# Embedding of a vision transformer: 8 groups of 112-row tiles become 7 groups of 128-row tiles

## What was changed

The embedding has 7 groups instead of 8. A group holds two patch rows of all 64 images, so its tiles have 128 rows, ordered by image and patch row, and there are 98 tiles instead of 112. Positions and bias now differ from group to group: VectorE adds them once in a table of 14 partitions, the table is written to DRAM, and SyncE reads each group's two patch rows back, broadcast to the 64 images, into one of two slots. The loops are written out instead of counted by a register. In the normalising stage an image's tokens are ordered by group, patch column and patch row; the maxima of q, k and v are taken over 28 tokens (29 in the first group) of 16 images at a time instead of all 197 tokens of 2 images; GpSimd lays the rows of ones; and VectorE's maxima of the weights come ahead of the wait for ScalarE. The copy of attention's output reads its source in the new order.

```diff
-PB = 8
-ROWS = PB * SIDE
-NG = B // PB
+PB = 16
+NG = SIDE // 2
+ROWS = 2 * B
...
-        x = I["x"].rearrange("b c (hp r) w -> b hp c (r w)", r=PATCH)
-        h_dst = p.hD[:, 1:, :].rearrange("b (hp wp) d -> b hp (wp d)", hp=SIDE)
+        x = I["x"].rearrange("b c (g e r) w -> g c b e (r w)", g=NG, r=PATCH)
+        h_dst = p.hD[:, 1:, :].rearrange("b (g e wp) d -> g b e (wp d)", g=NG, wp=SIDE)
...
-                        sp.dma_start(x_tile[:, slot, ch].rearrange("p r w -> p (r w)"),
-                                     x[bass.ds(g * PB, PB), :, ch, :]).then_inc(x_in[slot], 16)
+                        sp.dma_start(x_tile[:, g % 2, ch].rearrange("p r w -> p (r w)"), x[g, ch]).then_inc(x_in[g % 2], 16)
+
+                def positions(g):
+                    rows = p.posD[2 * SIDE * g:2 * SIDE * (g + 1), :].rearrange("(o e w) d -> o e (w d)", o=1, e=2)
+                    sp.dma_start(posb[:, g % 2].rearrange("p w d -> p (w d)"),
+                                 rows.broadcast_to([B, 2, SIDE * D])).then_inc(pos_in[g % 2], 16)
+                load(0)
+                sp.wait_ge(tab_out, 16)
+                positions(0)
                 sp.wait_ge(x_in[0], 48)
+                load(1)
+                positions(1)
+                for g in range(NG):
+                    sp.wait_ge(xs_ready, SIDE * (g + 1))
+                    if g + 2 < NG:
+                        load(g + 2)
+                    sp.wait_ge(h_ready, SIDE * (g + 1))
+                    if g + 2 < NG:
+                        positions(g + 2)
+                    sp.dma_start(h_dst[g], p.h[:, SIDE * g:SIDE * (g + 1), :].rearrange("p a d -> p (a d)")).then_inc(h_out, 16)
...
-                for b in range(PB):
-                    act.dma_start(posb[b * SIDE:(b + 1) * SIDE],
-                                  pos[1:, :].rearrange("(hp wp) d -> hp wp d", hp=SIDE)).then_inc(pos_in, 16)
+                act.dma_start(table, pos[1:, :].rearrange("(hp wp) d -> hp wp d", hp=SIDE)).then_inc(tab_in, 16)
...
+                act.wait_ge(tab_s, 1)
+                act.dma_start(p.posD[:].rearrange("(hp wp) d -> hp wp d", hp=SIDE), table).then_inc(tab_out, 16)
...
-                    pool.tensor_tensor(posb[:], posb[:], bias[:].rearrange("p (o d) -> p o d", o=1)
-                                       .broadcast_to([ROWS, SIDE, D]), ALU.add).then_inc(pos_s, 1)
-                    pool.tensor_tensor(p.cls[:], p.cls[:], crow[:], ALU.add).then_inc(pos_s, 1)
...
-                        last = nc.tensor.transpose(tp[w % 2][:, k // 3, (k % 3) * ROWS:(k % 3 + 1) * ROWS],
-                                                   src, p.idf[0:ROWS, 0:ROWS])
+                        last = nc.tensor.transpose(tp[t % 2][:, k // 3, (k % 3) * ROWS:(k % 3 + 1) * ROWS],
+                                                   xs[:, t % 2, k * 128:(k + 1) * 128], p.idf[:])
...
+                dve.wait_ge(tab_in, 32)
+                dve.tensor_tensor(table, table, bias[:].rearrange("p (o d) -> p o d", o=1).broadcast_to([2 * NG, SIDE, D]),
+                                  ALU.add).then_inc(tab_s, 1)
+                dve.wait_ge(cls_in, 32)
+                dve.tensor_tensor(p.cls[:], p.cls[:], crow[:], ALU.add).then_inc(cls_s, 1)
+                for g in range(NG):
+                    dve.wait_ge(pos_in[g % 2], 16 * (g // 2) + 16)
...
+        def columns(g):
+            return (1 + 2 * SIDE * g, 2 * SIDE) if g else (0, 2 * SIDE + 1)
...
+            @block.gpsimd
+            def _(pool):
+                pool.memset(x1[D1:KB], 1.0).then_inc(ones_ok, 1)
+                pool.wait_ge(ones_ok, 1)
...
-                        o = pq[0:chunk(j), 2 * (d % 2) + k, 0:2 * SEQ]
-                        cols = bass.ds((PAIRS * g + q) * 2 * SEQ, 2 * SEQ)
-                        nc.tensor.matmul(o, cw0[:, m], p.x0f[:, cols], start=True, stop=False)
-                        last = nc.tensor.matmul(o, cw1[:, m], p.x1f[:, cols], start=False, stop=True)
+                        o = pq[0:chunk(j), 2 * (d % 2) + k, 0:PB * n].rearrange("p (b x) -> p b x", b=PB)
+                        images = slice(PB * q, PB * (q + 1))
+                        nc.tensor.matmul(o, cw0[:, m], x0[:, images, first:first + n], start=True, stop=False)
+                        last = nc.tensor.matmul(o, cw1[:, m], x1[:, images, first:first + n], start=False, stop=True)
...
-                link(dve.memset(x1[D1:KB], 1.0))
...
-                        to = dst[0:rows, bass.ds(g * PB, PB), 1 + 2 * SIDE * w2:1 + 2 * SIDE * (w2 + 1)]
-                        ins = dve.tensor_scalar(to.rearrange("p b (u hp) -> p u b hp", u=2),
-                                                src.rearrange("p u (b hp) -> p u b hp", b=PB), MAGIC, MAGIC, ALU.add, ALU.subtract)
+                        first = 1 + 2 * SIDE * g + 4 * w2
+                        ins = dve.tensor_scalar(dst[0:rows, :, first:first + 4].rearrange("p b (u e) -> p b u e", e=2),
+                                                src.rearrange("p u (b e) -> p b u e", e=2), MAGIC, MAGIC, ALU.add, ALU.subtract)
...
-                        dve.tensor_scalar(o[:, bass.ds(first + 1, SEQ - 1)].rearrange("p (hp wp) -> p hp wp", wp=SIDE),
-                                          src[:, 1:SEQ].rearrange("p (wp hp) -> p hp wp", hp=SIDE), less, None,
+                        dve.tensor_scalar(o[:, bass.ds(first + 1, SEQ - 1)].rearrange("p (g e wp) -> p g e wp", e=2, wp=SIDE),
+                                          src[:, 1:SEQ].rearrange("p (g wp e) -> p g e wp", e=2, wp=SIDE), less, None,
                                           ALU.subtract).then_inc(o_out, 1)
```

More of the change, by code:

```diff
@@ L266, in embed @@
         w_tok = p.sb("w_tok", [128, KCH, D], F32, c)
-        posb = p.sb("posb", [ROWS, SIDE, D], F32, c)
-        bias = p.sb("tok_bias", [ROWS, D], F32, c)
+        posb = p.sb("posb", [ROWS, 2, SIDE, D], F32, c)
+        table = posb[0:2 * NG, 1]
+        bias = p.sb("tok_bias", [2 * NG, D], F32, c)
         xs = p.sb("x_patches", [ROWS, 2, KCH * 128], F32, c)
@@ L284, in _, with load @@
             def _(sp):
-                def load(g, slot):
+                def load(g):
                     for ch in range(C_IMG):
-                        sp.dma_start(x_tile[:, slot, ch].rearrange("p r w -> p (r w)"),
-                                     x[bass.ds(g * PB, PB), :, ch, :]).then_inc(x_in[slot], 16)
-                load(0, 0)
-                sp.wait_ge(x_in[0], 48)
[L291 to L304, removed]
+                        sp.dma_start(x_tile[:, g % 2, ch].rearrange("p r w -> p (r w)"), x[g, ch]).then_inc(x_in[g % 2], 16)
[6 more added lines that the diff above has]
+                positions(0)
+                sp.wait_ge(x_in[0], 48)
+                load(1)
[8 more added lines that the diff above has]
+                    sp.dma_start(h_dst[g], p.h[:, SIDE * g:SIDE * (g + 1), :].rearrange("p a d -> p (a d)")).then_inc(h_out, 16)
                 sp.wait_ge(h_out, 16 * NG)
@@ L314, in _ @@
[L314 to L325, removed]
@@ L329, in _ @@
+                act.wait_ge(cls_s, 1)
+                act.dma_start(p.hD[:, 0, :], p.cls[0:B, :]).then_inc(cls_out, 16)
+                for t in range(NG * SIDE):
+                    act.wait_ge(tp_done, t + 1)
+                    need(act, mm_done, t - 1)
+                    nc.scalar.copy(xt[:, t % 2, :].rearrange("p (a n) -> p a n", a=2),
+                                   tp[t % 2][:, :, 0:3 * ROWS]).then_inc(xt_ready, 1)
                 act.wait_ge(cls_out, 16)
+                act.wait_ge(tab_out, 16)
@@ L341, in _, with transposes @@
                           allow_small_or_imprecise_dtypes=True).then_inc(id_s, 1)
-                def tables():
-                    pool.wait_ge(pos_in, 16 * (PB + 3))
-                    pool.tensor_tensor(posb[:], posb[:], bias[:].rearrange("p (o d) -> p o d", o=1)
-                                       .broadcast_to([ROWS, SIDE, D]), ALU.add).then_inc(pos_s, 1)
-                    pool.tensor_tensor(p.cls[:], p.cls[:], crow[:], ALU.add).then_inc(pos_s, 1)
[L349 to L361, removed]
+                for g in range(NG):
+                    s = g % 2
+                    pool.wait_ge(x_in[s], 48 * (g // 2) + 48)
+                    for w in range(SIDE):
+                        need(pool, tp_done, SIDE * g + w - 1)
+                        src = x_tile[:, s, :, :, w * PATCH:(w + 1) * PATCH].rearrange("p c r w -> p (c r) w")
+                        pool.tensor_scalar(xs[:, w % 2, :].rearrange("p (f w) -> p f w", w=PATCH), src, 1.0, 0.0,
+                                           ALU.mult, ALU.add).then_inc(xs_ready, 1)
             @block.tensor
             def _(pe):
-                def transposes(i, s, w):
-                    t = 28 * i + 14 * s + w
+                def transposes(t):
                     pe.wait_ge(xs_ready, t + 1)
@@ L379, in products @@
                     for k in range(KCH):
```

(137 more changed lines are left out.)

37 lines of the change are left out of this document (14 added, 23 removed).

## The computation

```python
B, C, H, W_IMG, P, D = (64, 3, 224, 224, 16, 192)
N_PATCH = H // P * (W_IMG // P)          # 196
SEQ = N_PATCH + 1

def _patchify(x):
    b = x.shape[0]
    hp, wp = (H // P, W_IMG // P)
    x = x.reshape(b, C, hp, P, wp, P)
    x = x.transpose(0, 2, 4, 1, 3, 5)
    return x.reshape(b, hp * wp, C * P * P)

tokens = jnp.einsum('bnf,fd->bnd', _patchify(x), W) + b
cls = jnp.broadcast_to(class_token, (B, 1, D))
h = jnp.concatenate([cls, tokens], axis=1) + pos_table[None, :, :]

# attention: fake_quant scales by the largest absolute value of the tensor
y = fake_quant(_layernorm(h))
qkv = jnp.einsum('bnc,oc->bno', y, fake_quant(w_qkv)) + b_qkv
attn = jax.nn.softmax(jnp.einsum('bhnd,bhmd->bhnm', fake_quant(q), fake_quant(k)) * scale)
out = jnp.einsum('bhnm,bhmd->bhnd', fake_quant(attn), fake_quant(v))
h = h + jnp.einsum('bnc,oc->bno', fake_quant(out), fake_quant(w_proj)) + b_proj
h = h + ffn(_layernorm(h))
```

## Baseline

| what | value |
|---|---|
| time, median of 3 | 2109.23 us (2109.01 to 2110.04) |
| the profiled execution's own time | 2105.84 us |
| span of the profile | 2104.1 us |
| TensorE busy (matmul) | 1513.8 us, 72% |
| VectorE busy | 1461.4 us, 69% |
| ScalarE busy | 1389.2 us, 66% |
| GpSimd busy | 1173.1 us, 56% |
| embedding, first copy of pixels | 41.3 us |
| embedding, last product begins | 326.6 us (a group of 24 product instructions) |
| first operation of the normalising stage on SyncE | 339.3 us |

### Profiler output for the unedited kernel

How to read it: one execution, slowest core, us unless ns; L and a number is a source line. 1 busy time by engine, 2 the same in 40 slices (tenths; PEclk the granted TensorE clock), 3 DMA queues, 4 the chain that set the end, 5 groups by cost and what they waited for, 6 DMA issues and landing times. The chain is left out here.

```text
span 2104.1 us, 51848 instructions
## 1 busy us (share of the span) xinstructions
PE 1513.8 (72%) x12472; PEld 1017.3 (48%) x12473; DVE 1461.4 (69%) x3645; ACT 1389.2 (66%) x3984; POOL 1173.1 (56%) x1918
## 2 busy tenths in 40 slices
PE   1999993885565565565378988688882999995653
PEld 1999992441111111111134444355541988884552
DVE  0555556897777777777556666788886777774996
ACT  0222221452999999999689998577762766664885
POOL 2333330004666666666255554277776788885897
PEclk9999996796555555555555555555555999997887
DMA  5434321000212222222254453544443455554785
GB/s 169 166 159 183 158 102 35 1 0 27 94 71 72 84 81 71 82 85 71 73 131 139 146 148 106 172 152 158 152 135 108 134 142 141 144 147 142 216 271 161
DMA packets 183980, 254.10 MB, mean 121 GB/s; under 512 B 28154, under 2 KB 147243, under 8 KB 180208
## 3 DMA queue, kind: packets, MB, share of 16 engines
q1 hardware_dynamic: 136256, 192.53, 29.8%
q0 software_dynamic: 19840, 39.17, 5.2%
q10 hardware_dynamic: 27808, 21.50, 3.2%
HBM read 140.66 MB, written 107.86 MB: 118 GB/s over the span
## 5 line engine op out<-in xcount | busy, mean ns | idle before, releaser
L984 ACT ACTIVATE exps_summed<-s,neg_shift 128x197 f32<-128x197 f32 x1184 | 482.7, 478 | 34.3 <-POOL neg_shift L851 32.9
L1021 DVE TENSOR_REDUCE score_max<-s 128x788 f32 (+2 forms) x320 | 284.9, 894 | 107.9 <-PE s L925 95.6
L984 ACT ACTIVATION_READ_ACCUMULATOR exps_summed<-s,neg_shift (+1 forms) x1184 | 304.5, 260 | 0.0
L1383 ACT ACTIVATE exps<-st,scalars 128x788 f32<-128x788 f32 (+1 forms) x320 | 246.3, 894 | 15.5 <-PE st L1292 15.4
L2064 POOL DMA_INDIRECT expert_sums<-y_tile,row_places x216 | 216.8, 1004 | 59.6 <-issue 28.8
L380 PE MATMUL mm<-w_tok,x_transposed 128*112 128x192 f32 x1344 | 238.6, 328 | 0.0
L324 ACT COPY x_transposed<-tp 128x672 f32<-128x672 f32 x112 | 80.5, 719 | 238.6 <-PE tp L371 238.6
L357 POOL TENSOR_SCALAR x_patches<-x_tile 112x768 f32<-112x768 f32 x112 | 93.1, 831 | 221.1 <-PE tp L371 181.7
L380 PEld LDWEIGHTS mm<-w_tok,x_transposed 128*112 128x112 f32 x1344 | 214.5, 178 | 0.2
L925 PE MATMUL s<-k_int,qk_int 16*128 16x197 bf16 x768 | 98.7, 355 | 139.0 <-ACT exps_summed L984 125.9
L1203 POOL TENSOR_SCALAR probs<-exps 128x788 bf16<-128x788 f32 (+1 forms) x160 | 130.1, 819 | 101.5 <-ACT exps L1383 101.2
(11 more groups left out here) (416 smaller groups left out, 4543.5 us busy)
## 6 DMA issues: line engine op xcount, KB each, us to landing
x_tile<-in_x SPq DMA_DIRECT2D x24, 1568.0 KB
z_tile<-listed_rows SPq DMA_DIRECT2D x108, 196.0 KB
v_ints<-v_slots SPq DMA_DIRECT2D x32, 480.0 KB, 2.5
v_slots_in<-v_ints SPq DMA_DIRECT2D x32, 480.0 KB, 3.6
q_ints<-qk_int SPq DMA_DIRECT2D x32, 295.5 KB, 2.6
k_ints<-k_int SPq DMA_DIRECT2D x32, 295.5 KB, 2.5
q_shifted<-q_ints SPq DMA_DIRECT2D x32, 295.5 KB, 3.7
k_ones<-k_ints SPq DMA_DIRECT2D x32, 295.5 KB, 4.5
```

The lines of the kernel that those rows point to most:

```text
L984: act.activation(gone[:, v % 2, k], ps[v % 3][:, k, 0:SEQ], ACT.Exp, scale=alpha, bias=nb[:, s, to:to + 1], accum_out=p.lsum[:, bass.ds(n ...
L1021: dve.tensor_reduce(columns(m, u), src, op=ALU.max, axis=AXL.X).then_inc(max_done, 1)
L1383: act.activation(ex[:, v % 4, 0:size(u)], src, ACT.Exp, scale=alpha, bias=p.col(C_LNSA)).then_inc(e_ready, 1)
```

## Timing with the edit

Run time went down by 3.4%.

| | before | after |
|---|---|---|
| time, median | 2109.64 us (2109.01 to 2110.2) | 2039.01 us (2035.82 to 2039.43) |
| the profiled execution's own time | 2105.84 us | 2038.77 us |
| span of the profile | 2104.1 us | 2037.0 us |

The kernel is 70.6 us faster by the medians: after over before is 0.9662, with a 95% interval of 0.9645 to 0.9679. The one before took 2105.84 us, under the lowest of its four timed runs. Executions of one kernel differ by 3 to 7 us: 3.6 in the range after, and 7.2 among seven runs of the kernel before that were timed beside the experiments (2105.45 to 2112.61).

A forecast was written before the change was run, and what follows sets the result against it. TensorE, always busy from 50 us, was taken to bound the kernel until 327 us. Gains of 27 + 19 + 2.5 + 2.5 + 9.5 + 3 = 63.5 us gave 2046 us, with 2036 to 2066 us held likely.

The forecast's parts named there:

- the first pixels: Embedding's start: 64 images outermost put the pixel load on all DMA engines, first copy near 22 us, 19 us less.
- the ones: Normalising stage: VectorE's 10.6 us of ones go to idle GpSimd, a wait may take 1 back: 9.5 us less.
- the normalising loop: Normalising: 49 turns instead of 56 and 70 maxima instead of 80 over the same elements, about 3 us less.
- a stall after the second tile: Embedding, between second and third tile: GpSimd's 6 us of tables goes, about 2.5 us less.
- The tiles: Embedding on TensorE: products keep 1.96 us at 128 rows, 98 tiles x 2.61 against 112 x 2.53, 27 us less.
- The last store: End of the embedding: the last store, on more engines, ends about 2.5 us sooner.
- Attention: Attention should keep its time; the output's new order of reading costs the same elements.
- The feared way to end slower: Loads stay on half the engines, two-element runs double VectorE's spreading in normalising and output operations: about 2120 us; slower 0.02.

## Afterwards

### Why the prediction was right, and which of its terms were off

The forecast was 2046 us, with 2036 to 2066 as its range, and 63.5 us of gain. The kernel after took 2039.01 us, against 2109.64 before. The direction and the main mechanisms were right, and the miss is one of sizes: the first pixels gained 4.5 us more than their term and the ones 1.5 more, the normalising loop 0.6 less, and a term of 2.5 us for a stall after the second tile did not come at all. The gain between the two profiled executions, 67.1 us, has three main parts: the first pixels arrive 23.5 us sooner, 98 tiles of 2.61 us take the place of 112 of 2.53, and 10.6 us of laying ones leave VectorE's chain.

**The tiles: 27 us forecast, 27.6 measured (283.4 less 255.8).** The reasoning was that a product streams 192 columns whatever the number of its rows, while a transpose streams as many columns as there are rows. The kernel after shows 1.95 us for twelve product instructions and 0.66 for six transposes, in all 2.61 us as forecast, 98 of them 255.8 us against 283.4. With five of six products cut from 128 to 112 rows, a tile kept its 2.61 us and the kernel its time (2038.47 us, one execution), so the rows are free in a product. From the first copy to the last product the kernels differ by 27.5 us, for which this term and the next stall's were forecast together at 29.5.

**The first pixels: 19 us forecast, 23.5 measured (41.34 to 17.83 us).** The step read from the trace was that a load with 8 images outermost runs on half of the 16 DMA engines, since the share was 0.5 at 205 to 219 GB/s. It held: with 64 outermost the share is 1.0 at 398 to 426 GB/s, and one busy engine moves 26 to 27 GB/s in both kernels. With the pixels of the kernel after loaded as pieces of 8 rows, 4 partitions apart, share and rate fell back to 0.50 and 204 GB/s, the first copy came at 32.67 us and the kernel took 2048.1 us. So 14.8 of the 23.5 us are the doubled rate. That the engines alone set it is argued from the rate of one engine and not isolated: such pieces also reach fewer landing places (the runs look as if a set of partitions shared one way into SBUF that takes about 27 GB/s), and pieces of 16 rows, 8 partitions apart, kept all 16 engines busy at 210 GB/s and had their first copy at 31.47 us. The Trainium skill has this rule in "DMA: Bandwidth & Descriptors", section "Why a DMA increments its semaphore by 16 and not by 1": a DMA uses the largest number of engines, up to 16, that divides the outermost counts of both sides. The shares measured here agree with it: 0.5 for 8, 0.88 for 14, 1.0 for 16 and 64.

The other 8.7 us came although the first group has 0.7 MB more pixels. Before, the first microseconds went to eight copies of the position table: between 4 and 10 us the engines were 98% busy and moved 186 GB/s, and in the kernel after they moved 398 there at 97%. The forecast kept 7 us for weights and tables, which was too much: 5.5 MB at 398 GB/s are 13.8 of the 17.8 us, which leaves 4. That those copies are what held the engines is read from the windows, and no run tested it by itself.

**The stall after the second tile: 2.5 us forecast, and no gain measured.** This step of the prediction failed. GpSimd's tables did leave the path: TensorE had waited 1.76 us for GpSimd before its third tile. But the class row's addition, which moved to VectorE, now ran at 19.31 us, after its table had landed behind the pixels, and ScalarE waited for it before it loaded its function table (from 20.32 us, 1.28 long) and made its first copy out of PSUM. So the products began 4.63 us after the first copy of pixels, against 3.24 before. The first twelve ran at about half pace in both kernels, 4.21 and 3.87 us against 2.12 later. In all the fourth tile's transposes began 12.05 us after the first copy, against 11.45 before. In the kernel after with the ones back on VectorE the products began just as late, but the first twelve took 2.22 us, and the fourth tile's transposes came after 9.3 us. That pace changes from execution to execution; why is open. It may be part of why executions of one kernel differ.

**The last store: 2.5 us forecast, 2.8 measured.** From the last product to the next stage it is 5.85 us now and 8.65 before. The store moved 204 GB/s with a share of 0.49 before (335 to 337 us) and 430 with 1.03 after (282 to 284 us).

**The ones off VectorE: 9.5 us forecast, 11.0 measured, 10.6 when undone.** The forecast took 1 us off for a wait for the weights' loads. It missed the gap of 2.68 us that stood ahead of the operation and goes with it, and the wait is 2.46 us. The operation put back on VectorE cost 2049.58 - 2039.01 = 10.6 us (11.8 by their ratios to the kernel before), and the first normalised row came 24.6 us after the stage's start instead of 13.7.

**The normalising loop: 3 us forecast, 2.4 measured.** There are fewer, longer operations over the same elements. The stretch from the first normalised row to attention took 132.0 us before and 129.7 after, but 128.1 to 130.6 in the variants of the kernel after that loaded pixels in spread pieces or had the ones on VectorE, so the gain is known to about 1.5 us. The rounding of rows took 0.45 us of 256 elements instead of 0.37 of 224, 1.75 and 1.67 ns an element: the runs of two elements cost about 5% there and not a doubling. **Attention: no change forecast, none seen.** Reading its output in the new order takes 415 ns a copy against 416, and the span behind normalising is the same within 0.1 us.

The feared way to end slower had two halves, that the loads stay on half the engines and that short runs double VectorE's work. Neither came true. With half the engines for the pixels alone, at 204 to 216 GB/s, the kernel took 2048.1 us, still faster than before; with positions and stores on half of them as well, as the fear had it, nothing was run.

### What to carry to other kernels

- Where a matmul streams a fixed weight matrix against loaded rows, filling the last partitions was free: twelve instructions of 192 columns took 1.96 us at 112 rows and 1.95 at 128.
- Divide a transfer's rate by its share before believing in a bandwidth limit. In the kernel before, 205 to 219 GB/s at 0.5 was half of the engines at 26 to 27 GB/s each. But a share of 1.0 can hide another limit: 16 rows 8 partitions apart had it at 210 GB/s. Order the partitions so that each DMA has a multiple of 16 outermost and fills all 128 partitions by itself, as the load at 426 GB/s does.
- Undoing a layout in an experiment can bring in a limit that neither kernel has. Loads cut into pieces of 14 or 16 adjacent rows, or of 8 rows 16 apart, moved only 101 to 115 GB/s and made the kernels slower than before. Only a further run with the same pieces 4 rows apart (204 GB/s) showed that the landing places were the cause.

### What the runs showed of the hardware that was not expected

- The rate of one DMA into SBUF depends on which partitions its rows land in, and pieces queued behind each other don't add up: 16 pieces that together filled all 128 partitions stayed at 109 GB/s. The rates were: 14 adjacent rows with 14 engines 101 to 108 GB/s; 16 adjacent with 8 engines 115; 8 rows 16 apart with 8 engines 109; 16 rows 8 apart with 16 engines 210; 8 rows 4 apart with 8 engines 204; the whole tile of 128 rows with 16 engines 426. The Trainium skill, "SBUF — State Buffer", section "Door 1: The DMA port swizzle", gives a map from partitions to 16 ports of about 27 GB/s each. By that map, as an estimate, these six reach 4, 4, 4, 8, 8 and 16 ports, for 109, 109, 109, 218, 218 and 436 GB/s; all six rates agree within 8%.
- TensorE's first twelve product instructions took 4.21 us in one execution and 2.22 in another of almost the same kernel, and 3.87 in the kernel before, against 2.12 later on, while the granted clock read 1.00 in all of these stretches.
- Laying ones in 3 partitions of 12608 bf16 elements takes GpSimd 10.60 us and VectorE 10.56.
